# The 192-wide projections contracted as one tile of 128 rows and two row tiles of 64, queries and keys in three output tiles

## The diff under test

The 192 features of an activation are transposed into one plane of features 0 to 127 (750 columns) and a half plane of 375 columns, whose partitions 0 to 63 hold features 128 to 191 of tokens 0 to 374 and whose partitions 64 to 127 hold the same features of tokens 375 to 749. The second transposing unit is therefore three pairs of transposes, of 128 and of 64 features, and its eviction is 375 columns wide. A projection is two matmuls of 128 rows, and then two of 64 rows each, on the rows 0 to 63 and 64 to 127 of the array and into the two banks of the PSUM buffer; the second weight plane W[:, 1] holds the same 64 rows twice. Columns of a unit are cut as 375 + 375 instead of 500 + 250, token units hold the tiles t and t + 3 instead of 2t and 2t + 1. Queries and keys are three output tiles of 128 features instead of four of 96, so the eviction, the split and the store run three times per input, and each store is six DMAs by segments instead of three. The input of b = 1 goes to the tile h1 and no longer waits for b = 0; the weights are loaded in more pieces, most of them behind it. ORDER is a new merge of the lanes (all turns differ; only the first line is shown).

```diff
 VS = 32
 SPLIT = 500
 C0 = 512 - SPLIT
+HALF = T // 2
+C1 = 512 - HALF
+KA, KB = 128, 64
+NQ = 3
 RING = 3
 NEG = -1.0e30
 
...
 
 QRUNS = ((0, 3, 0, True), (3, 2, 1, True), (5, 1, 2, True))
 KRUNS = ((0, 3, 0, False), (3, 2, 0, False), (5, 1, 0, False))
-QK_ORDER = (0, NK, 1, NK + 1)
+
+SEGMENTS = (((0, 96, 0, 0), (96, 32, NK, 0)),
+            ((0, 64, NK, 32), (64, 64, 1, 0)),
+            ((0, 32, 1, 64), (32, 96, NK + 1, 0)))
 HT = H // NK
 FF = (0, 1, 1)
 MPARTS = 2
...
-    for n in range(2 * NK):
+    for n in range(NQ):
         m += [("M", "qk", n)] + [("M", "sp", n, k) for k in range(4)] + [("M", "pw", n)]
...
-m25 n3 m n12 m5 n m n m n2 m n6 m16 n m5 n5 m15 n2 m3 n3 m6 n2 m5 s4 n s10 m2 t b t s5 e s2 e2 s e3 v e s e2 s4
...
+m22 n3 m3 n14 m3 n4 m n4 m4 n m18 n m4 n3 m n m15 n5 m n3 m7 s14 m t2 s6 e3 s b e s e s e s2 e2 s2 v e s e v t2
...
-        W = sb("W", [KH, NK, W96])
+        W = sb("W", [128, 2, W96])
+        Bq = sb("Bq", [128, NQ, 2])
...
-        yT = sb("yT", [KH, NK, T])
+        yT = sb("yT", [128, T + HALF])
...
 
         @block.sync
         def _(sp):
+            def weights(sem_, o, width, to=None):
+
+                to = o if to is None else to
+                for p0, p1, plane, a, k in ((0, KH, 0, 0, 0), (KH, KA, 0, 0, 1), (0, KB, 1, KA - KH, 1),
+                                            (KB, KA, 1, KA - KH, 1)):
+                    sp.dma_start(W[p0:p1, plane, to:to + width], w96[a:a + p1 - p0, k, o:o + width]
+                                 ).then_inc(sem_, 16)
+
             def run():
                 for b, key in ORDER:
                     st, what = key[:2]
                     r = SPACE[b]
                     if key == ("M", "x"):
-                        if b:
-                            sp.wait_ge(*filled_at(b - 1, ("M", "xt", NK - 1)))
+                        if b >= 2:
+                            sp.wait_ge(*filled_at(HAD_SPACE[b], ("M", "xt", NK - 1)))
                         if b >= 3:
                             sp.wait_ge(*stored.at(b - 2, 0))
-                        sp.dma_start(xin[:, :, :], one(x, b).rearrange("o (n p) d -> p (o n) d", p=P)
+                        sp.dma_start(source[b][:, :, :], one(x, b).rearrange("o (n p) d -> p (o n) d", p=P)
                                      ).then_inc(x_in.of(b), 16)
                     elif what == "pw":
 
                         n = key[2]
-                        tile = QK_ORDER[n]
                         sp.wait_ge(*split.at(b, 4 * (n + 1)))
-                        for at, count, part, spread in QRUNS if tile < NK else KRUNS:
-                            src = parts[r][:, n % 2, part:part + 1, :].to_broadcast([KH, count, T]) if spread \
-                                else parts[r][:, n % 2, part:part + count, :]
-                            sp.dma_start(one(stackd, b)[:, tile, at:at + count].rearrange("o r p t -> p (o r) t"), src
-                                         ).then_inc(stack_w[n].of(b), 16)
+                        for p0, rows_, tile, to in SEGMENTS[n]:
+                            for at, count, part, spread in QRUNS if tile < NK else KRUNS:
+                                own = parts[r][p0:p0 + rows_, n % 2]
+                                own = own[:, part:part + 1, :].to_broadcast([rows_, count, T]) if spread \
+                                    else own[:, part:part + count, :]
+                                sp.dma_start(one(stackd, b)[:, tile, at:at + count, to:to + rows_].rearrange(
+                                    "o r p t -> p (o r) t"), own).then_inc(stack_w[n].of(b), 16)
                     elif what == "ld":
 
                         g = key[2]
...
                         sp.dma_start(one(out, b)[:, P * (NT - 1):T - 1, :].rearrange("o (n p) d -> p (o n) d", p=P - 1),
                                      xin[0:P - 1, NT - 1:NT, :]).then_inc(stored.sem, 16)
                     if b == 0 and key == ("M", "x"):
-                        sp.dma_start(W[:, :, 0:DI], w96[:, :, 0:DI]).then_inc(w_in, 16)
+                        weights(w_in, 0, DI)
                         sp.dma_start(Cc[:, :], cols).then_inc(w_in, 16)
+                    if b == 1 and key == ("M", "x"):
                         sp.dma_start(W3[:, :, :], w128).then_inc(w_all, 16)
                         sp.dma_start(R[:, :], rows).then_inc(w_all, 16)
-                        sp.dma_start(W[:, :, DI:W96], w96[:, :, DI:W96]).then_inc(w_all, 16)
+                        for n in range(NQ):
+                            for p0, rows_, tile, to in SEGMENTS[n]:
+                                sp.dma_start(Bq[p0:p0 + rows_, n, :], cols[to:to + rows_, C_QK + tile:C_QK + tile + 2]
+                                             ).then_inc(w_all, 16)
+                        for t, to in ((0, 0), (1, 2), (2, 1), (3, 3)):
+                            weights(w_all, O_QK + KH * t, KH, O_QK + KH * to)
+                        weights(w_all, O_V, W96 - O_V)
 
             run()
             sp.wait_ge(stored.sem, 32 * (B + 1))
...
             def turn(b, key, src):
 
                 d = ring(b, key)
-                for i in range(NT):
-                    c = C0 + P * i
-                    mm = nc.tensor.transpose(d[0:KH, c:c + P], src[:, i, :], idf[0:P, 0:P])
+                if key[2] == 0:
+                    for i in range(NT):
+                        c = C1 + P * i
+                        mm = nc.tensor.transpose(d[0:KA, c:c + P], src[:, i, 0:KA], idf[0:P, 0:P])
+                else:
+                    for i in range(NT // 2):
+                        c = C1 + P * i
+                        nc.tensor.transpose(d[0:KA, c:c + P], src[:, i + 3, D - KA:D], idf[0:P, 0:P])
+                        mm = nc.tensor.transpose(d[0:KB, c:c + P], src[:, i, KA:D], idf[0:P, 0:P])
                 return mm
 
             def by_feature(b, key, w, src, m):
 
                 d = ring(b, key)
                 n = len(w)
-                for s, e in cuts(0, T):
+                for s in (0, HALF):
                     for k in range(n):
-                        mm = nc.tensor.matmul(d[0:m, C0 + s:C0 + e], w[k], src[k][:, s:e],
+                        mm = nc.tensor.matmul(d[0:m, C1 + s:C1 + s + HALF], w[k], src[k][:, s:s + HALF],
                                               start=(k == 0), stop=(k == n - 1))
                 return mm
 
...
                 d = ring(b, key)
                 n = len(w)
                 for o in range(2):
-                    i = 2 * key[2] + o
+                    i = key[2] + NT // 2 * o
                     for k in range(n):
                         mm = nc.tensor.matmul(d[0:P, 512 * o:512 * o + width], src[k][:, P * i:P * (i + 1)], w[k],
                                               start=(k == 0), stop=(k == n - 1))
+                return mm
+
+            def features_of(b, key, o, src):
+
+                d = ring(b, key)
+                for n in range(2):
+                    c = C1 + HALF * n
+                    nc.tensor.matmul(d[:, c:c + HALF], W[:, 0, o:o + KA], src[:, HALF * n:HALF * (n + 1)],
+                                     start=True, stop=False)
+                for n in range(2):
+                    c = C1 + HALF * n
+                    mm = nc.tensor.matmul(d[:, c:c + HALF], W[KB * n:KB * (n + 1), 1, o:o + KA],
+                                          src[KB * n:KB * (n + 1), T:T + HALF], start=False, stop=True)
+                return mm
+
+            def tokens_of(b, key, src, o, width):
+
+                d = ring(b, key)
+                for n in range(2):
+                    i = key[2] + NT // 2 * n
+                    nc.tensor.matmul(d[0:P, 512 * n:512 * n + width], src[:, P * i:P * (i + 1)], W[:, 0, o:o + width],
+                                     start=True, stop=False)
+                for n in range(2):
+                    c = T + P * key[2]
+                    mm = nc.tensor.matmul(d[0:P, 512 * n:512 * n + width], src[KB * n:KB * (n + 1), c:c + P],
+                                          W[KB * n:KB * (n + 1), 1, o:o + width], start=False, stop=True)
                 return mm
 
             def maxima_scores(d, st, g, i, h):
...
-                        mm = turn(b, key, xin[:, :, KH * n:KH * (n + 1)])
+                        mm = turn(b, key, source[b])
                     elif what == "xe":
                         if b < 2:
-                            pe.wait_ge(w_in, 32)
+                            pe.wait_ge(w_in, W_IN)
                         pe.wait_ge(*emptied_at(b, ("M", "xt", NK - 1)))
-                        mm = by_feature(b, key, wk(O_IN + 128 * n, 128), tiles_of(xT[r]), 128)
+                        mm = features_of(b, key, O_IN + 128 * n, xT[r])
...
-                        mm = turn(b, key, hn[r][:, :, KH * n:KH * (n + 1)])
+                        mm = turn(b, key, hn[r])
                     elif what == "qk":
                         pe.wait_ge(*emptied_at(b, ("M", "nt", NK - 1)))
```

(72 more changed lines are left out.)

53 lines of the change are left out of this document (25 added, 28 removed).

## The computation

```python
def tok(x, W_in, conv_w, conv_b, W_x, W_z, W_out, gamma, beta):      # DI = 384
    xe = einsum('bld,ed->ble', x, W_in)
    h = silu(depthwise_conv(xe, conv_w, 4 taps) + conv_b)
    y = einsum('blf,df->bld', silu(h @ W_x.T) * silu(h @ W_z.T), W_out)
    return gamma * (y - mean) / (std + EPS) + beta

def attn(x, w_attn, b_attn, w_proj, b_proj):                          # 12 heads of 16
    q, k, v = split(x @ w_attn.T + b_attn, 3)
    return softmax(causal(q @ k.T / 4)) @ v @ w_proj.T + b_proj

def ffn(x, Wqk, bqk, Wv, bv, conv_w, conv_b, glob, pos_bias, Wg1, bg1, Wg2, bg2, Wp, bp):
    w_e = top 2 of softmax(relu(x @ Wg1 + bg1) @ Wg2 + bg2), renormalised
    q, k = split(x @ Wqk + bqk)                                       # 3 experts of 64
    for e in 0, 1, 2:                    # expert 0 convolves its queries
        ys[e] = softmax(causal(q[e] @ k[e].T / 8)) @ (x @ Wv[e] + bv[e])
    return (ys * w_e) @ Wp + bp

h = tok(x)
h = h + attn(layernorm(h))
h = h + ffn(layernorm(h))                # rows 0..748 are stored
```

## The kernel as it stood

| what | us |
|---|---|
| median of 3 runs | 807.07 (803.52 to 807.09) |
| the profiled execution's own time | 807.55 |
| its span, first to last instruction | 805.7 |
| TensorE busy | 717.8 (89%) |
| VectorE busy | 497.5 (62%) |
| ScalarE busy | 316.4 (39%) |
| GpSimd busy | 104.9 (13%) |

### One profiled run, no edit

How to read it: one execution, slowest core, us unless ns; L and a number is a source line. 1 busy time by engine, 2 the same in 40 slices (tenths; PEclk the granted TensorE clock), 3 DMA queues, 4 the chain that set the end, 5 groups by cost and what they waited for, 6 DMA issues and landing times.

```text
span 805.7 us, 11638 instructions
## 1 busy us (share of the span) xinstructions
PE 717.8 (89%) x4568; PEld 471.2 (58%) x4568; DVE 497.5 (62%) x1086; ACT 316.4 (39%) x446; POOL 104.9 (13%) x153
## 2 busy tenths in 40 slices
PE   4698999898999999999998899999999999966994
PEld 2366566454565566666575466765675566654664
DVE  0656558747699774877474965776786574136711
ACT  1222220472525544423536642335347533615140
POOL 3003402030005113100012002300020000020000
PEclk9799996999999998999999999999999999978695
DMA  6100063026320000251310000205500020000000
GB/s 183 54 1 0 1 186 102 3 64 167 88 60 1 1 3 1 59 145 45 101 50 11 3 1 1 59 2 135 155 2 1 3 60 28 4 29 1 2 1 29
DMA packets 27875, 37.05 MB, mean 46 GB/s; under 512 B 2637, under 2 KB 27353, under 8 KB 27694
## 3 DMA queue, kind: packets, MB, share of 16 engines
q1 hardware_dynamic: 27822, 36.32, 16.8%
HBM read 19.97 MB, written 16.34 MB: 45 GB/s over the span
## 4 chain that ended last, share of the span: by engine, by line
PE 70%; DVE 15%; ACT 8%; issue 3%; DMA 2%; POOL 1%; DVEq 0%; ACTq 0%
PE ps L586 23%; PE acc L652 13%; PE ps L597 10%; PE ps L637 5%; DVE m L1089 4%; PE ps L615 4%; ACT pt L839 3%; PE ps L607 3%; DVE m L1085 3%; PE ps L577 2%; PE ps L633 2%; PE ps L660 2%; PE ps L640 2%; PE ps L634 2%; DMA xin<-x_dram 1%
## 5 line engine op out<-in xcount | busy, mean ns | idle before, releaser
L839 ACT ACTIVATE pt<-ps 125x750 f32<-125x750 f32 (+4 forms) x168 | 103.9, 656 | 152.2 <-PE ps L634 69.6
L637 PE MATMUL ps<-qs,ks 98*128 98x250 bf16 (+3 forms) x384 | 88.5, 309 | 9.5 <-DVE m L1089 2.9
L586 PE MATMUL ps<-cv,W 128*128 128x500 f32 (+1 forms) x288 | 93.8, 484 | 2.8 <-DVE cv L1014 2.8
L615 PE MATMUL ps<-ks,qs 96*128 96x500 bf16 (+3 forms) x384 | 86.4, 314 | 10.6 <-DVE m L1089 4.1
L1085 DVE TENSOR_REDUCE m<-ps 125x1 f32<-125x625 f32 (+1 forms) x96 | 78.5, 865 | 25.3 <-PE ps L617 25.0
L1089 DVE TENSOR_REDUCE m<-ps 125x4 f32<-125x500 f32 (+2 forms) x72 | 70.4, 1019 | 17.4 <-PE ps L617 17.2
L586 PEld LDWEIGHTS ps<-cv,W 128*128 128x128 f32 x288 | 54.7, 192 | 40.4 <-issue 34.7
L843 ACT ACTIVATE pt<-ps 125x1000 f32<-125x1000 f32 (+1 forms) x72 | 60.0, 866 | 37.9 <-PE ps L640 37.7
L640 PE MATMUL ps<-mask_k,idb 125*128 125x125 bf16 x360 | 74.8, 224 | 0.0
L652 PE MATMUL acc<-pt,vaug 125*32 125x250 f32 (+3 forms) x960 | 66.9, 391 | 2.8 <-ACT pt L843 1.5
L637 PEld LDWEIGHTS ps<-qs,ks 98*128 98x128 bf16 x384 | 36.6, 99 | 52.4 <-issue 12.9
(11 more groups left out here) (152 smaller groups left out, 1144.5 us busy)
## 6 DMA issues: line engine op xcount, KB each, us to landing
stackd<-parts SPq DMA_DIRECT2D x16, 421.9 KB, 3.6
stackd<-parts SPq DMA_DIRECT2D x16, 281.2 KB, 4.1
qs<-stackd SPq DMA_DIRECT2D x8, 562.5 KB, 4.9
ks<-stackd SPq DMA_DIRECT2D x8, 562.5 KB, 6.6
xin<-x_dram SPq DMA_DIRECT2D x4, 562.5 KB
stackd<-parts SPq DMA_DIRECT2D x16, 140.6 KB, 4.2
qs<-stackd SPq DMA_DIRECT2D x8, 281.2 KB, 3.6
ks<-stackd SPq DMA_DIRECT2D x8, 281.2 KB, 5.0
```

Source lines behind the costliest of these rows:

```text
L586: mm = nc.tensor.matmul(d[0:m, C0 + s:C0 + e], w[k], src[k][:, s:e], start=(k == 0), stop=(k == n - 1))
L615: nc.tensor.matmul(d[0:WL, c + s:c + e], qs[0:STACK, SLOT[g], h + k, P * i:P * i + WL], ks[0:STACK, SLOT[g], h + k, s:e], start=True, stop ...
L637: mm = nc.tensor.matmul(d[0:WL, c + s:c + e], ks[:, SLOT[g], h + k, P * i:P * i + WL], qs[:, SLOT[g], h + k, s:e], start=True, stop=not diag)
L839: ins = nc.scalar.activation(pt[:, i % 2, h, a0:T], ring(b, key)[0:P, C0 + a0:C0 + T], ACT.Exp, scale=HD ** -0.5 if st == "F" else DH ** -0.5)
```

## A guess before measuring

TensorE was taken to bound the kernel, 717.8 of 805.7 us busy. Of 61 us, with 56.3 from projections and 4.7 us of waiting at the start, it credited 37, about 60%: 770 us, range 748 to 796.

## Timing with the edit

The kernel now needs 4.3% less time.

The changed kernel takes 770.23 us (median of 4 runs, 768.74 to 771.7) against 805.3 us (4 runs): a ratio of 0.957, 95% interval 0.953 to 0.962, so 35 us less. The profiled execution has a span of 766.8 us against 805.7, 39 us less. The times and ratios here are of the executions at the usual clock; one of 894 us and one of 815 us, both at a much lower granted clock than the others of their kernel, are left out.

A forecast was written before the change was run, and what follows sets the result against it.

The forecast's parts named there:

- That TensorE bounds the kernel: Whole kernel: TensorE was taken as the bound, busy 717.8 of 805.7 us and 70% of the chain that ended last.
- the 64-row halves overlap: fp32 projections of the 192 inputs: two 64-row halves can run side by side; no row tile had run before.
- Three pass times instead of four, 56.3 us on TensorE: Projections, 193 us together: 17.4 us from xe and fq, 20.2 by token, 18.7 from queries and keys.
- The 20.2 us forecast for the 48 token projections: Projections by token: a quarter of their 80.7 us saved on TensorE if the halves overlap.
- two weight loads of 0.19 us for each of 84 projections, 32 us: Strongest way to slower: no overlap and loads exposed at the changes, about 823 us; chance of slower 0.06.
- The fourth tile of queries and keys, put as part of 18.7 us on TensorE and 11.8 us on VectorE: Queries and keys: three output tiles instead of four, within 7/16 of 42.8 us; VectorE loses four rounds of splitting.
- The early input, 4.7 us: Start: input of b = 1 loads ahead of most weights, removing the 4.7 us TensorE waited for it.

## Review

### Why the prediction was right in its time and wrong in its terms

The prediction was 770 us and the time is 770.23. The prediction got there by a sum of 61 us of which it credited 37, and no working stood behind these 60%. That the total came true is luck in good part: the largest term was more than twice too large, and much of the rest came with the order of work and the clock, which were in no term. Of the 39 us between the two profiled executions, 22 are less work on TensorE, 9 less time at half clock while it is busy, and 8 less idle time.

- **That TensorE bounds the kernel, and that the 64-row halves overlap**, was right. The halves of a pass start 6 to 7 ns apart. The page "TensorE: Matmul & The Clock Gate" of the Trainium skill (Part 3, The mechanism and Measured speedup vs the span model) has about 4 ns between matmuls on different row groups; the trace differs a little and agrees in kind.
- **Three pass times instead of four, 56.3 us on TensorE**, was the step that failed: the projections fell from 193 to 170.9 us, 22 us. Around a change between full and half tiles the weight loads do not run a pass ahead, and each projection has four rounds of passes that take 0.1 us more, 0.4 us in all; why it is 0.1 us is not shown. By feature 0.62 us of overlap pays 0.4 and leaves 0.24: 2.53 us became 2.29. By token the passes are half as long, and the overlap of 0.3 us is used up: 1.34 us in the mean before, 1.34 after, and 1.33 with full rows. The 20.2 us forecast for the 48 token projections measured 3 by busy time and nothing per projection. The prediction had this cost, two weight loads of 0.19 us for each of 84 projections, 32 us, but only for the case in which the halves do not overlap. It came in full beside the overlap: 84 times 0.4 is 34 us, and 56.3 less 34 is the 22 us measured. With the row tiles replaced by full rows and all else kept (the values are then not the reference's) the kernel took 781.6 us, 11 us more: that is all that they bring.
- **The fourth tile of queries and keys, put as part of 18.7 us on TensorE and 11.8 us on VectorE**, is the largest part of what was measured by taking one thing back. The group of query and key matmuls fell by 14.1 us. With four tiles set back into the new order the kernel took 786.6 us, 15 us more (by ratio), though the tile itself is 9 us of TensorE: the rest came with a lower granted clock (0.948 to 0.952 over three executions against 0.953 to 0.960), which the tile is not shown to cause. TensorE idled only 2 us more, so the splits of VectorE hardly showed. The added steps were placed by hand in an order fitted to three tiles, and what that placing costs is not shown.
- **The early input, 4.7 us**, came to more, and by another path. The wait of 4.7 us for the transfer is gone, but TensorE then waits 4.3 us for ScalarE to evict the transposes; the gain is that the projections of the second input no longer stand behind the first gates. With that input loaded behind the weights the kernel took 778.2 us, 7 us more: TensorE waited 9.8 us instead of 4.3, and ran its next projections at half clock.
- **The clock was missing from the sum.** The granted clock of the whole span rose from 0.947 to 0.960 in the profiled executions. In full-speed time the span lost 0.053 x 805.7 = 43 us before and 0.040 x 766.8 = 31 us after: 12 of their 39 us, of which 9 fall into busy time. In most other executions the gain was smaller (0.953 after, 0.943 to 0.955 before). That it follows from the waits removed is likely, but not shown as a whole.
- **The order of work was missing too, and it is what the gain hangs on.** With all of the change but the order of before, less the steps of the fourth tile, the kernel took 796.1 us: of the 35 us only 10 are left. TensorE idled 97.0 us instead of 79.8, and was busy 12 us longer for the same matmuls at the lower clock, 0.940. In that order it stood 10.7 us before the first gate matmuls, while the projections of the second input, transposed since 24 us, were behind them. It began these gates at 34.7 us and the kernel before at 35.4, so the early input bought next to nothing there. It waited another 8.5 us for rows and stacks of queries and keys, where with four tiles in that order it was 1.6: the fourth tile's work had covered it. With four tiles in the old order it took 789.3 us, 7 us less than with three (by ratio 6, within the uncertainty of the two).

So the main cause is less work on TensorE, 22 us of projections, in an order of work refitted so that it is not waited away: without the new order 10 of the 35 us are left. Taken back one at a time from the changed kernel, three tiles are worth 15 us, row tiles 11, the early input 7, each uncertain by 5 to 6 us, and the new order 24 beside them. These do not add. Fewer tiles alone, in the old order, gave nothing. Whether the order earns its share only by filling what the others open is argued and not shown: what the new order would do to the kernel before was not tried.

### What to carry to other kernels

Price a row-tiled matmul by its passes and by its changes of tile form: here in and out cost 0.4 us, so halves of two 375-column passes paid and halves of 192 columns did not. Work taken off the binding engine also takes away what covered a wait: look which transfer or chain comes next, and refit the order before judging the change. An early wait of the matmul engine costs more than its length when the clock falls behind it, so load the second input ahead of weights that nothing needs yet, and let the order of work use it: here it gained nothing while its projections stood behind the first gates.

### What the runs showed of the hardware

- Full passes of 375 fp32 columns follow each other after 0.315 us with the weight load one pass ahead; in and out of 64-row tiles it is 0.41 to 0.42 us for four rounds, with the load of the halves starting only with the halves. For passes of 192 columns it is 0.163 and 0.26 us.
- After a wait of 9.8 us, within which the granted clock fell to half, the four passes of 375 columns took 2.84 us at 1.2 GHz and 1.53 at 2.4 GHz; the granted clock from 20 to 50 us was 0.72, against 0.94 where the wait was 4.3 us.
- The mean granted clock was 0.953 to 0.960 over four executions with the new order, and 0.940 to 0.951 over four with the old one and the same matmuls, where TensorE idled 17 us more.
- The clock differs between executions of one kernel, and the span with it: 801.0 us at 0.955 and 807.6 at 0.943, both of the kernel before.
